# Three banks for the projections of a local attention stack, and a new place for the probabilities' transposes

## The diff under test

pO is given up and its bank becomes a third one for projections; the output projection writes into the first quarter of pT[1], and waits for both copies out of pT first. TensorE issues the third projection ahead of the probabilities' transposes. ScalarE copies those transposes after its first raw copy, where it did so after the second.

```diff
@@ -1401,10 +1401,9 @@
         stats, work = sb("stats", [P, CH, 6]), sb("work", [P, 9, CH])
         xn1, xnT = sb("xn1", [P, CH, D]), sb("xnT", [P, CW])
         gate = sb("gate", [P, NF, CW])
-        pA = [ps(f"pA{n}", [P, CW]) for n in range(2)]
+        pA = [ps(f"pA{n}", [P, CW]) for n in range(3)]
         pS = ps("pS", [P, 2, HP, DH])
         pT = [ps(f"pT{n}", [P, CH, P]) for n in range(2)]
-        pO = ps("pO", [P, CW])
         pF = ps("pF", [P, CW])
 
         G = lambda n, k=1: c.new_signal(n, k)
@@ -1470,8 +1469,8 @@
         FULL = [(s, k, j) for s in range(TB) for k, j in [("p", j) for j in range(5)] +
                 ([("f", f) for f in range(NF)] if s % 4 == 3 else [("f", NF + f) for f in range(NF)] if s % 4 == 0 else []) +
                 [("p", 5)]]
-        BANK = {item: i % 2 for i, item in enumerate(FULL)}
-        assert len(FULL) % 2 == 0
+        BANK = {item: i % 3 for i, item in enumerate(FULL)}
+        assert len(FULL) % 3 == 0
 
         def bank_of(now, kind, j):
             return pA[BANK[(now.s, kind, j)]]
@@ -1658,6 +1657,8 @@
                         need(pe, exp_ready, b2, 2)
                     if p % 4 == 0:
                         need(pe, aoT_ready, b2, p // 4 + 1 - 2)
+                    if p == 4:
+                        need(pe, x1_ready, b2, 0)
                     ins_ = pe.transpose(pT[p // 4][:, p % 4, :], pr[:, p, :, :].rearrange("p a d -> p (a d)"), c.ident[:])
                     if p % 4 == 3:
                         ins_.then_inc(PT_done.sem, 1)
@@ -1718,9 +1719,9 @@
                 need(pe, wo_in, Layer(b2.layer), 16)
                 need(pe, x1_ready, b2, 0)
                 for p in range(HP):
-                    if p % 4 == 0:
-                        need(pe, aoT_ready, b2, p // 4 + 1)
-                    ins_ = pe.matmul(pO[:, 0:P], wo[:, p, :], aoT[:, p, :], start=p == 0, stop=p == HP - 1)
+                    if p == 0:
+                        need(pe, aoT_ready, b2, 2)
+                    ins_ = pe.matmul(pT[1][:, 0, :], wo[:, p, :], aoT[:, p, :], start=p == 0, stop=p == HP - 1)
                 ins_.then_inc(wo_done.sem, 1)
 
             def feed_first(now):
@@ -1758,10 +1759,10 @@
                 if a:
                     project_(now, 0)
                     project_(now, 1)
+                if a:
+                    project_(now, 2)
                 if b2:
                     turn_weights(b2)
-                if a:
-                    project_(now, 2)
                 if b1:
                     turn_qk(b1, 0)
                 if b2:
@@ -1857,10 +1858,10 @@
                 a, b1, b2, g = now.a, now.b1, now.b2, now.g
                 if a:
                     evict(now, 0)
-                    evict(now, 1)
                 if b2:
                     copy_weights(b2)
                 if a:
+                    evict(now, 1)
                     evict(now, 2)
                     square(a, 0)
                 if b1:
@@ -1993,10 +1994,10 @@
                 need(dve, xsT_ready, b2, 1)
                 need(dve, x2_done, b2.group(), 0 if s == CH - 1 else -1)
                 held = xsT[s % 4]
-                dve.tensor_tensor(x1[k][LO, at:at + P], pO[LO, 0:P], held[LO, 0:P], ALU.add)
+                dve.tensor_tensor(x1[k][LO, at:at + P], pT[1][LO, 0, :], held[LO, 0:P], ALU.add)
                 if s == CH - 1:
-                    dve.tensor_tensor(x1[1][HI_, 0:1], pO[HI_, P - 1:P], held[HI_, P:P + 1], ALU.add)
-                dve.tensor_tensor(x1[k][HI_, at + 1:at + P + 1], pO[HI_, 0:P], held[HI_, 1:P + 1], ALU.add).then_inc(x1_ready.sem, 1)
+                    dve.tensor_tensor(x1[1][HI_, 0:1], pT[1][HI_, 0, P - 1:P], held[HI_, P:P + 1], ALU.add)
+                dve.tensor_tensor(x1[k][HI_, at + 1:at + P + 1], pT[1][HI_, 0, :], held[HI_, 1:P + 1], ALU.add).then_inc(x1_ready.sem, 1)
 
             def moments(g):
                 need(dve, xt_done, g, 1)
```

## The computation

```python
def attn_layer(x, Wqkv, qs, ksc, Wo):        # 16 heads of 64
    q, k, v = jnp.split(x @ Wqkv, 3, -1)     # sh: to (b, heads, n, 64)
    q, k, v = (sh(q), sh(k), sh(v))
    q = l2norm(q) * qs
    k = l2norm(k) * ksc
    q = q * cos * scale + rotate_half(q) * sin * scale
    k = k * cos * inv + rotate_half(k) * sin * inv
    out = local_attention(q, k, v)           # windows of 32, each sees itself and the one before
    return out.transpose(0, 2, 1, 3).reshape(b, n, INNER) @ Wo

def ffn_layer(x, g, bln, W1, b1, W2, b2):
    xn = layernorm(x) * g + bln
    a, gate = jnp.split(xn @ W1 + b1, 2, -1)
    return a * gelu(gate) @ W2 + b2
```

## Where the time went without the edit

| quantity | before |
|---|---|
| time, median of three runs | 6590.15 us |
| time of the profiled execution | 6566.09 us |
| its span | 6564.3 us |
| TensorE (PE) busy | 5802.4 us (88%) |
| VectorE (DVE) busy | 4884.6 us (74%) |
| ScalarE (ACT) busy | 4024.8 us (61%) |
| GpSimd (POOL) busy | 2412.3 us (37%) |
| PE busy within 1400 to 4760 us, in the local stack | 2994.48 of 3360 us |
| granted clock of PE in that stretch | 0.99 |

### One profiled run, no edit

One profiled execution on the slowest core, in us unless ns is written; L12 is line 12 of the kernel. 1 busy time (PEld: TensorE's weight loads), 2 busy tenths in 40 slices (PEclk: granted clock), 3 DMA queues, 4 the chain that ended last, 5 costly groups with the idle time before them and its releaser, 6 DMA issues. The chain is left out here.

```text
span 6564.3 us, 212423 instructions
## 1 busy us (share of the span) xinstructions
PE 5802.4 (88%) x78176; PEld 3425.5 (52%) x78176; DVE 4884.6 (74%) x9914; ACT 4024.8 (61%) x8862; POOL 2412.3 (37%) x3081
## 2 busy tenths in 40 slices
PE   6997799989999988998898999868999949998888
PEld 2443566666666666666666666533444423435555
DVE  7886788888888888888888888776666568874444
ACT  3664677777777777777777777744444425662221
POOL 1322555555555555555555555511121212320000
PEclk8998999999999999999999999989999979999999
DMA  3110322222222222222222222224222121110000
GB/s 75 42 39 16 80 59 60 72 62 58 61 71 62 59 68 66 58 61 74 61 59 60 73 61 58 61 75 139 68 68 74 42 61 39 42 30 30 0 0 13
DMA packets 326523, 370.40 MB, mean 56 GB/s; under 512 B 80209, under 2 KB 219601, under 8 KB 325585
## 3 DMA queue, kind: packets, MB, share of 16 engines
q1 hardware_dynamic: 325584, 357.87, 21.2%
HBM read 115.64 MB, written 39.85 MB: 24 GB/s over the span
## 5 line engine op out<-in xcount | busy, mean ns | idle before, releaser
L1652 PE MATMUL pA_local<-wqkv_local,xsT_local 128*128 128x512 f32 x2304 | 1191.3, 613 | 80.2 <-issue 62.0
L1611 POOL TENSOR_TENSOR rot_local<-raw_local,tab_local 128x512 f32<-128x512 f32 x768 | 962.7, 1275 | 673.7 <-DVE qk_local L1936 673.7
L1619 POOL TENSOR_TENSOR qk_local<-qk_local,inv_local 128x1024 f32<-128x1024 f32 x384 | 728.1, 1912 | 1013.7 <-DVE inv_local L1975 1013.7
L1813 ACT ACTIVATE raw_local<-pA_local 128x512 f32<-128x512 f32 x768 | 459.6, 641 | 460.2 <-PE pA_local L1652 447.7
L1853 ACT ACTIVATE pr_local<-pS_local,mx_local 128x64 f32<-128x64 f32 x3072 | 647.6, 370 | 3.7 <-DVE mx_local L1987 3.7
L1936 DVE TENSOR_TENSOR qk_local<-raw_local,tab_local 128x512 f32<-128x512 f32 x768 | 622.1, 849 | 2.8 <-ACT raw_local L1813 2.7
L857 DVE TENSOR_REDUCE peaks_low_rank<-ring_low_rank 128x1 f32<-128x512 f32 (+3 forms) x608 | 398.0, 663 | 268.6 <-PE ring_low_rank L743 156.3
L943 ACT ACTIVATE prob_low_rank<-s_low_rank 128x1024 f32<-128x1024 f32 (+3 forms) x384 | 310.1, 810 | 419.0 <-PE s_low_rank L793 387.9
L1951 DVE TENSOR_REDUCE ssq_local<-sq_local 128x16 f32<-128x1024 f32 x384 | 465.6, 1213 | 109.6 <-ACT sq_local L1818 107.1
L1686 PEld LDWEIGHTS pT_local<-ident,qk_local 128*128 128x128 f32 x3072 | 354.0, 142 | 300.0 <-POOL qk_local L1619 160.0
L1652 PEld LDWEIGHTS pA_local<-wqkv_local,xsT_local 128*128 128x128 f32 x2304 | 371.7, 191 | 256.4 <-issue 213.8
(11 more groups left out here) (404 smaller groups left out, 12077.0 us busy)
## 6 DMA issues: line engine op xcount, KB each, us to landing
v_local<-vt_local SPq DMA_DIRECT2D x3072, 64.0 KB
scratch_low<-split_low_rank SPq DMA_DIRECT2D x64, 384.0 KB, 2.6
k_low_rank<-scratch_low SPq DMA_DIRECT2D x128, 128.0 KB
q_low_rank<-scratch_low SPq DMA_DIRECT2D x32, 384.0 KB
k_mha<-scratch_mha SPq DMA_DIRECT2D x96, 96.0 KB
wqkv_local<-in_local_wqkv SPq DMA_DIRECT2D x36, 256.0 KB, 3.6
k_rope<-scratch_mha SPq DMA_DIRECT2D x96, 96.0 KB
q_low_rank<-scratch_low SPq DMA_DIRECT2D x32, 256.0 KB
```

The lines of the kernel that those rows point to most:

```text
L1611: ins_ = pool.tensor_tensor(ro[:, :, m * half:(m + 1) * half], rw[:, :, (1 - m) * half:(2 - m) * half], sine, ALU.mult)
L1619: pool.tensor_tensor(part, part, inv[:, m, :].unsqueeze(2).broadcast_to([P, H, DH]), ALU.mult).then_inc(scaled[m].sem, 1)
L1652: pe.matmul(bank_of(now, "p", j)[:], xsT[a.s % 4][:, 0:P], wqkv[:, j * CW:(j + 1) * CW], start=True, stop=True) \
L1813: act.activation(raw[:, j, :], bank_of(now, "p", j)[:], ACT.Copy).then_inc(raw_ready.sem, 1)
```

## Timing with the edit

New time over old: 1.0045, so close to no change.

| kernel | median | lowest to highest | runs | ratio to before, 95% interval |
|---|---|---|---|---|
| before | 6588.68 us | 6584.97 to 6594.46 us | 5 | |
| the change | 6615.65 us | 6600.41 to 6629.21 us | 5 | 1.0045 (1.0031 to 1.0058) |

The change makes the kernel 0.45% slower, about 30 us. Its profiled execution took 6600.41 us (span 6598.7 us), 34.3 us over the profiled 6566.09 us of before. It is the fastest of its five executions, 15 us under their median.

A forecast was written before the change was run, and what follows sets the result against it. TensorE, nearly always at work in the local stack, was taken as the bound. Over 48 groups of four steps, 5 us lost to 26 us gained, middle 10 us gained, gave 6580 us, range 6545 to 6622 us.

The forecast's parts named there:

- a group of four: Local stack, four steps: one loses 0.25 us, two nothing, one gains 0.15 to 0.8 us; 48 groups, middle 10 us gained.
- a step as about 17 us: Local stack: 192 steps of about 17 us each, the rest of the kernel untouched.
- The loss where TensorE comes late: Steps where TensorE waited for nothing: transposes start 1.02 us later, q's follow after 1.3 us; 0.25 us lost.
- The gain: Steps where TensorE waited over 1 us for the exponentials and GpSimd is early: up to 0.8 us gained.
- Where GpSimd's scaling releases q's transposes: Steps with a 0.45 us wait filled: 0.2 us possible, but q's transposes wait 0.46 us for GpSimd; nothing gained.
- The third bank: Extra projection bank in the local stack: adds little, since hardly a wait for a bank is seen.
- The strongest way to the other side: ScalarE stands still behind its first raw copy; a third of steps pass 0.5 us on, kernel 6625 us; slower 0.26.

## Afterwards

### Why the prediction was wrong

The prediction was 6580 us and a small gain, 10 us, with 6545 to 6622 us as its range; the kernel took 6615.65 us against 6588.68 us, a ratio of 1.0045 (1.0031 to 1.0058). The range holds the time, the direction is wrong.

**The main cause.** TensorE's new order, the third projection ahead of the probabilities' transposes, costs the time, and most of it in the one step of eight that follows the loop's branch. With that order alone undone, and the three banks and ScalarE's new order kept, the ratio to before was 0.9983, 41 us under the change. With the projection early only in the step behind the branch, everything else as in that kernel, it was 1.0034: 34 us from one moved projection in eight steps. The same move in the fifth step alone cost nothing (0.9984). With the projection put back only behind the branch, the rest of the change kept, the ratio was 0.9998, 31 us under the change; put back only in the two steps where TensorE comes late, it was 1.0008, 24 us under. Each ratio has an interval of about 0.1% (7 to 9 us) to either side, so the parts need not add up to 41 us.

**The step that failed: four steps taken as typical.** I sorted the steps by what TensorE waited for and took a group of four as one loss of 0.25 us, two of nothing and one gain of 0.15 to 0.8 us. The loop has eight steps, and the step behind its branch is of a kind that was not in the sum. TensorE issues three or four matmuls there and then stands still at "issue" until about 3 us after the start of the first. It begins the probabilities' transposes on average 1.07 us after the exponentials have ended before the change, 1.77 us after them with the three banks and the old order, and 2.73 us after them with the change. The row of before named the exponentials all the same, with 0.84 us in the pass looked at. A projection moved into such a gap isn't there to be issued either. It adds its own time ahead of the transposes, and no longer hides the copies behind them: from the output projection's end to q's transposes that step took 6.52 us before, 7.02 us with the three banks and TensorE's old order, and 7.63 us with the change. The prediction also took a step as about 17 us; a pass of eight took 150.57 us, 18.8 us a step, but its sum doesn't use this number.

**The loss where TensorE comes late was sized at half.** The mechanism was right: the projection had hidden the copies that free the transposes' banks, and a new wait for those copies of 0.3 us appeared. The term was 0.25 us and measured 0.50 us, in both steps (3.29 to 3.79 us). I had added the busy times 1.04 and 1.02 us to 2.1 us; the transposes and the projection overlap at their ends, and by the starts the two took 1.74 us. But the 0.50 us are not the price of the order alone. With the three banks and TensorE's old order the two stretches took 3.57 and 3.77 us, since the second half of the transposes then waits for the residual, which reads the shared bank. The prediction had put nothing down for this wait; it made 25.8 us in 2,000 us with the banks alone, and the time was still that of before (0.9998).

**The gain was counted too often and did not show in the time.** It came once in eight steps and not in four, with 0.36 us, within the range that was given for it. With the projection early in that step alone the time was the same as with it early nowhere (0.9984 and 0.9983), but 0.36 us in 24 passes are 9 us, and the interval is nearly as wide.

**What held.** Where GpSimd's scaling releases q's transposes nothing is gained or lost: four of eight steps kept their stretch within 0.02 us. The third bank brings no gain together with the shared one that pays for it: both with the old order gave 0.9998. The strongest way to the other side was named wrongly. It had ScalarE standing still behind its first raw copy; with that kept and TensorE's order undone the kernel was faster than before, not slower.

**What stays open.** With the projection early behind the branch alone, a traced pass was 2.12 us longer. The exposed copies explain about 0.5 us of this. About 0.7 us more are longer waits at "issue". Why these grow when two matmuls change places was not tried. A further part, up to 0.6 us, is TensorE's clock: in 23 passes it fell from 2.4 to 1.2 GHz 19 times in place of 7. The whole change over before shows the same: 11 falls and 47.8 us at 1.2 GHz against 7 falls and 27.3 us, and passes without a fall of 151.00 us (13 of them) against 149.96 us (17 of them), so 1.0 us a pass of the loss is there at the full clock too. That the longer waits bring the falls is likely but was not tested. With the projection put back in the two steps where TensorE comes late, the time fell by 24 us, of which the traces show 9.

### What to carry to other kernels

A wait that carries an engine's name is only worth filling if that engine really ended last: compare the end of the named instruction with the start of the one that waited, above all in the first step behind a loop's branch. Before moving work out of a place, ask what it hides there; here 0.87 us of projection covered a copy, and only 0.36 us of it came back. Count a loop's steps one by one over a whole pass, the one behind the branch too, and size a gap by the starts of instructions, not by adding their busy times. Before calling what is left over unexplained, look at the granted clock of both kernels over the same passes.

### What the runs showed of the hardware

TensorE stood still at "issue" at fixed places of the loop, also within one unbroken group of matmuls. In the kernel after, right behind the branch and in the mix that follows:

```profile
3078.33 1.55 PE L1651 MATMUL pA_local<-wqkv_local,xsT_local 128*128 128x512 f32 x3 [1.13 <-issue]
...
3081.15 1.55 PE L1651 MATMUL pA_local<-wqkv_local,xsT_local 128*128 128x512 f32 x3 [1.27 <-issue]
...
3084.92 1.35 PE L1674 MATMUL pS_local<-v_local,PT_local 64*32 64x64 f32 x103
...
3087.70 0.43 PE L1674 MATMUL pS_local<-v_local,PT_local 64*32 64x64 f32 x25 [1.43 <-issue]
```

The DMA view of 3078 to 3079 us of that kernel has one packet on the queue of instructions (packets, MB, share of 16 engines), and none of that queue in the two microseconds before; that of 3085 to 3086 us has one again:

```profile
q8 instruction: 1, 0.02, 7.8%
```

```profile
q8 instruction: 1, 0.02, 6.5%
```

TensorE went on at 3081.15 and at 3087.70 us, 1.7 to 3.2 us after each. The pattern holds beyond these two: of the 128 waits at "issue" longer than 0.5 us that TensorE had between 800 and 4260 us of that kernel, every one ended 2.1 to 3.3 us after the start of a 16 KB packet on that queue. For moments taken at random in the same stretch this is so in 18%. That these waits are waits for instructions is argued from this and not tested by a run. The Trainium skill, "Runtime: NRT & Kernel Launch", section "Instruction fetch mechanics", says that a taken branch whose target lies outside the window of fetched pages has to fetch that page first, and that crossing a block of 16 KiB is mostly hidden. By the first, TensorE should stop behind the branch, and the trace agrees: it waited 1.13 us ahead of the first projection and 1.27 us ahead of the fourth matmul. The second doesn't hold here, if the waits are what they seem: the mix of 128 small matmuls was cut by 1.43 us with nothing to wait for, and the three rows at "issue" of the kernel after add up to 107.2 us in 2,000 us (44.4, 38.3 and 24.5), about 8.1 us in a pass of 151.81 us.

TensorE's granted clock fell behind such waits. The same place one pass later, in the kernel after:

```profile
3230.27 1.74 PE L1651 MATMUL pA_local<-wqkv_local,xsT_local 128*128 128x512 f32 x3 [2.08 <-issue]
3233.64 2.93 PE L1651 MATMUL pA_local<-wqkv_local,xsT_local 128*128 128x512 f32 x3 [1.63 <-issue]
3236.36 1.91 PE L1662 MATMUL pT_local<-ident,pr_local 128*128 128x128 f32 x8
```

The mean granted clock of 3231 to 3239 us was 0.57, against 1.00 in the 9 us before and behind. The three matmuls of the second lot took 2.93 us in place of 1.55 us, and the eight transposes 1.91 us in place of 1.04 us. In the 23 passes between the first and the last branch within the stack the clock went from 2.4 to 1.2 GHz 7 times before and 11 times in the kernel after, each time during or right behind a standstill of TensorE of 1.6 to 2.5 us. Not every standstill of this length was followed by a fall: the kernel before had 64 of at least 1.6 us in these passes. Over the five executions of the kernel after, the mean granted clock was 0.965, 0.967, 0.962, 0.963 and 0.961 at 6600.41, 6604.41, 6615.65, 6626.02 and 6629.21 us, so part of the spread between runs of one kernel goes with it.
